# x kept on chip in six slots to the end of its step, and a plain store of the sum

## The chip, the cores and the metric

The kernel runs on one core of one Trainium2 chip. The metric is the device time of one execution in microseconds (us). Before the change three runs took 735.03, 735.21 and 736.41 us; the median is 735.21 us.

## The reference, cut to what matters

x has 128 graphs of 128 nodes and 256 features; adj is one matrix of 128 x 128 for all of them. Two layers, each with a normalisation in front and a residual sum behind:

```python
h = jnp.maximum(_layernorm(x, axis=-1), 0.0)
x = x + _L0_gnn_ref(h, adj, adj, L0_gnn_b)      # one number for each graph and node
h = jnp.maximum(_layernorm(x, axis=-1), 0.0)
x = x + _L1_gnn_ref(h, ...)                     # masked attention with 8 heads
...
o = o @ w_proj + b_proj
ln = (o - mu) * jax.lax.rsqrt(var + LN_EPS) * ln_gamma + ln_beta
return o + ln
```

The first layer adds to each row of x one number (the maximum over a row of a product with adj), so the second normalisation of that row is the first one again, and the kernel normalises x once. The output is x + that number + o + ln. With mu and rstd of o, the kernel computes the last part as (o - mu) * (1 + gamma * rstd) + (mu + number) + beta + x.

## The kernel before, in words

**Steps and passes.** Four graphs (G = 4) make a step; there are 32 steps. A group of four graphs g is worked on over several steps of one software pipeline: x of g is loaded, normalised and split into two f16 parts (`h_parts`), these are transposed by DMA (`hT`), in step g TensorE does queries, keys, values, the first layer and the scores, in step g+1 the transposed scores, the exponentials and the first half of the weighted values, in step g+2 the rest: second half of the values, division by the sums (`spread`), output projection (`project_o`), the normalisation of o and the final sum.

**Order.** Each engine has its own order of work, written out by hand as a list of letters and numbers (ORDER for the steady steps, FIRST for step 0, LAST for what is left after step 31; a + means one step later). Each engine works through its list in order; semaphores hold it where it needs another engine's result. Nothing is scheduled at run time. The letters that matter here:

- TensorE: `Q0 Y0 Y1 Y2 Y3 E0 Q1 R0 Q2 R1 K0 S0 O0 Q3 L0 O1 N1 E1 O2 L1 V0 O3 K1 S1 P0 P1 P2 P3 V1 M0`. Q is the projection to queries and keys (L352), Y and P the values (L456 and, for the sums, L459), E the transposed scores (L424, L434), R `spread` (L471), K and N the masks (L373), S the scores (L395), O `project_o` (L486), L the first layer (L334), V the value projection (L364), M the transpose of the maxima (L405). O of graph b waits for the low part of o of graph b, which GpSimd makes.
- VectorE: `I0 Q0 I1 I2 O0 Q1 O1 Q2 S0 S1 S2 S3 Q3 B0 L0 X0 X1 L1 B1 B2 B3 G0 S4 S5 S6 S7 U0 F0 M0 F1 F2 F3`. I is `invert_sums` (L737 reciprocal, L740, L741, L745 for `rpair`, which R0 on TensorE waits for), O `scale_o` (L754, from which ScalarE makes `oT_hi`, L609), S row maxima (L718), F `finish`: two operations for each of two graphs, L776 then L785, all with both tensor inputs in on-chip memory.
- GpSimd: `C0 H0 H1 C1 H2 H3 C2 C3 X0 N0 W0 W1 W2 W3 K0 D0 D1`. C is `o_low` (L901) of a graph of g = t-2, H is `h_low` (L895) of a graph of group t+1 (only while there is a next group), X `invert_std_x` (L883 to L888), N `normalise_o` (L907 to L913), W `widen` (L925), K `keep_l0` (L918), D `store` (L939).
- SyncE: `X0 T0 C0`. X is `load_x` (L266; four loads of 128 KB, each waiting for a row maximum of the step), T the DMA transpose of the next group's `h_parts` (L282), C `copy_x` (L252).

**x and the output.** x has three slots on chip (SLOTS = 3). A slot is free once ScalarE has made h from it, so x is no longer on chip when the sum of its group is formed. Therefore SyncE copies x in memory to the output (`copy_x`, four DMAs a step), VectorE forms the rest of the sum in `y_sb`, with beta, and GpSimd's DMA adds it to the output in memory (`store`, `accum_op=ALU.add`, two halves a step), after the copies have landed. Only for the last group is x still there: there GpSimd adds beta to x on chip (`add_beta`, L932), VectorE adds that instead of beta, and SyncE stores the result plainly (`store_last`, L258).

Of the kernel before, what the change touches and what calls it, by code (L numbers as in the profile page):

```python
# [30 lines left out]
G = 4  # L31
# [10 lines left out]
SC_SLOTS = 4  # L42
ROW_TILES = 4
SLOTS = 3
SUM_SEL = 2.0 ** -8
ROW_SEL = 2.0 ** -8
OS = WS * ROW_SEL / SUM_SEL
# [7 lines left out]
def build(nc, x, adj, bias0, w_qkv, w_proj, b_proj, gamma, beta, out):  # L55
# [3 lines left out]
    with ExitStack() as ctx:  # L59
# [6 lines left out]
        def sem(name):  # L66
            return ctx.enter_context(nc.semaphore(name))
# [25 lines left out]
        wp_lo = sb("wp_lo", [P, DC, D], F16)  # L93
        mhalf = sb("mhalf", [P, G])

        x_sb = sb("x_sb", [P, SLOTS, G, D])
        y_sb = sb("y_sb", [P, G, D])
        st1 = sb("st1", [P, G, 6])
        mv1 = sb("mv1", [P, G, 2])
# [99 lines left out]
        norm2 = sem("norm2")  # L199
        w2_ready = sem("w2_ready")  # L200
        tw_ready = sem("tw_ready")
        copied = sem("copied")
        y_ready = sem("y_ready")
        stored = sem("stored")
        xb_ready = sem("xb_ready")
        last_stored = sem("last_stored")
        mask_psum = sem("mask_psum")
        mask_ready = sem("mask_ready")
        pool_zero = sem("pool_zero")
# [27 lines left out]
        @block.sync  # L237
        def _(sp):
            nc.sync.dma_start(x_sb[:, 0], xg[0]).then_inc(x_loaded, 16 * G)
            nc.sync.dma_start(adj_sb[:], adj).then_inc(adj_load, 16)  # L240
            nc.sync.dma_start(w_sb[:], w_qkv.rearrange("(c p) n -> p c n", p=P)).then_inc(core_load, 16)
            nc.sync.dma_start(wp_sb[:], w_proj.rearrange("(c p) n -> p c n", p=P)).then_inc(c_load, 16)
            nc.sync.dma_start(bias0_sb[:], bias0.rearrange("(p o) -> p o", o=1)).then_inc(c_load, 16)
            for vec, dst in ((gamma, gamma_sb), (beta, beta_sb), (b_proj, bproj_sb)):
                nc.sync.dma_start(dst[:], vec.rearrange("(o d) -> o d", o=1).to_broadcast([P, D])).then_inc(c_load, 16)

            def copy_x(t):

                wait(sp, copied, 16 * G * t)
                for b in range(G):  # L250
                    sp.wait_ge(smax_ready, UNITS * t + HC + b + 1)
                    nc.sync.dma_start(out[G * t + b], x[G * t + b]).then_inc(copied, 16)  # L252

            def store_last(i):

                sp.wait_ge(y_ready, G * (STEPS - 1) + 2 * (i + 1))
                half = slice(2 * i, 2 * i + 2)
                nc.sync.dma_start(og[STEPS - 1][:, half], t_sb[:, half]).then_inc(last_stored, 16)  # L258

            def load_x(t, par):  # L260

                wait(sp, h_ready, G * (t - 2))
                sp.wait_ge(x_loaded, 16 * G * t)
                for b in range(G):
                    wait(sp, smax_ready, UNITS * (t - 3) + b + 1 if t >= 3 else 0)
                    nc.sync.dma_start(x_sb[:, par, b], xg[t][:, b]).then_inc(x_loaded, 16)  # L266

            def first_transposes():
                for part, ready in enumerate((hhi_ready, hlo_ready)):
                    sp.wait_ge(ready, G)  # L270
                    nc.sync.dma_start_transpose(hT[:, 0, part].rearrange("p b c n -> p (b c) n"),
                                                h_parts[:, 0, part].rearrange("p b d -> p (b d)")).then_inc(
                                                    hT_in if part else hT_first, 16)

            def transpose_h(t, par):

                if t == 1:
                    sp.wait_ge(qk_psum, 1)
                wait(sp, v_psum, 2 * (t - 2))
                sp.wait_ge(hhi_ready, G * (t + 1))  # L280
                sp.wait_ge(hlo_ready, G * (t + 1))
                nc.sync.dma_start_transpose(hT[:, par].rearrange("p a b c n -> p (a b c) n"),  # L282
                                            h_parts[:, par].rearrange("p a b d -> p (a b d)")).then_inc(hT_in, 16)

            ORDER = ("X0 T0 C0").split()
            FIRST = ("T0 X0 C0").split()
            LAST = ("D0+ D1+").split()

            def step(t, kind, i, k, a, e, d, prep, norm, load):
                if kind == "C" and prep:  # L290
                    copy_x(t)
                elif kind == "D" and t == STEPS + 1:
                    store_last(i)
                elif kind == "T" and prep:
                    transpose_h(t + 1, (k + 1) % SLOTS)
                elif kind == "X" and load:
                    load_x(t + 3, k)

            load_x(1, 1)
            first_transposes()  # L300
            load_x(2, 2)
            pipeline(step, FIRST, ORDER, LAST)
            sp.wait_ge(last_stored, 32)


        @block.tensor
# [220 lines left out]
        def _(act):  # L527
# [13 lines left out]
            def rectify(t, par, b):  # L541
                if b == 0:
                    act.wait_ge(norm1, 4 * (t + 1))
                    wait(act, hlo_ready, G * t)
                nc.scalar.activation(h_sb[:, b], x_sb[:, par, b], ACT.Relu, bias=shift1[:, par, b:b + 1],  # L545
                                     scale=rstd1[:, par, b:b + 1]).then_inc(h_ready, 1)

            def h_high(t, par, b):
# [131 lines left out]
        def _(dve):  # L680
            nc.vector.memset(mhalf[:], -0.5).then_inc(dve_const, 1)

            def stats_x(t, par):
                dve.wait_ge(x_loaded, 16 * G * (t + 1))
                wait(dve, mv1_ready, G * t)
                for b in range(G):
                    nc.vector.bn_stats(st1[:, b], x_sb[:, par, b]).then_inc(stats1, 1)

            def aggregate_x(t):
                dve.wait_ge(stats1, G * (t + 1))  # L690
# [78 lines left out]
            def finish(g, i):  # L769

                for b in (i // 2 * 2, i // 2 * 2 + 1):
                    if i % 2 == 0:
                        dve.wait_ge(w2_ready, G * g + b + 1)
                        if b == 0:
                            wait(dve, y_ready, G * g)
                        nc.vector.scalar_tensor_tensor(t_sb[:, b], o_sb[:, b], mv2[:, b, 0:1], w2_sb[:, b],  # L776
                                                       ALU.subtract, ALU.mult).then_inc(tw_ready, 1)
                    else:
                        dve.wait_ge(tw_ready, G * g + b + 1)
                        if g == STEPS - 1:  # L780
                            dve.wait_ge(xb_ready, b + 1)
                        elif b == 0:
                            wait(dve, stored, 32 * g)
                        rest = x_sb[:, g % SLOTS, b] if g == STEPS - 1 else beta_sb[:]
                        nc.vector.scalar_tensor_tensor((t_sb if g == STEPS - 1 else y_sb)[:, b], t_sb[:, b], base2[:, b:b + 1], rest,  # L785
                                                       ALU.add, ALU.add).then_inc(y_ready, 1)


# [80 lines left out]
        def _(pool):  # L869
# [57 lines left out]

            def add_beta(g, b):

                if b == 0:  # L930
                    pool.wait_ge(h_ready, G * (g + 1))
                nc.gpsimd.tensor_tensor(x_sb[:, g % SLOTS, b], x_sb[:, g % SLOTS, b], beta_sb[:], ALU.add).then_inc(  # L932
                    xb_ready, 1)

            def store(g, i):
                pool.wait_ge(copied, 16 * G * (g + 1))
                pool.wait_ge(y_ready, G * g + 2 * (i + 1))
                half = slice(2 * i, 2 * i + 2)
                nc.gpsimd.dma_start(og[g][:, half], y_sb[:, half], accum_op=ALU.add).then_inc(stored, 16)  # L939

# [12 lines left out]
                nc.gpsimd.affine_select(out=lo_pick[:], in_=lo_pick[:], compare_op=ALU.not_equal, fill=-1.0, base=-UNITS,  # L955
                                        pattern=[[-HD, HC], [-1, UNITS]], channel_multiplier=1).then_inc(pool_const, 1)

            ORDER = ("C0 H0 H1 C1 H2 H3 C2 C3 X0 N0 W0 W1 W2 W3 K0 D0 D1").split()
            FIRST = ("H0 H1 Z0 H2 H3 X0").split()
            LAST = ("C0 B0+ C1 B1+ C2 C3 N0 W0 W1 W2 C0+ W3 C1+ C2+ C3+ K0 D0 D1 N0+ W0+ W1+ W2+ W3+ B2+ B3+").split()  # L960

            def step(t, kind, i, k, a, e, d, prep, norm, load):
                if kind == "C" and d:
                    o_low(t - 2, i)
                elif kind == "X" and norm:
                    invert_std_x(t + 2, (k + 2) % SLOTS)
                elif kind == "H" and prep:
                    h_low(t + 1, (k + 1) % SLOTS, i)
                elif kind == "Z":
                    later_constants()  # L970
                elif kind == "N" and d:
                    normalise_o(t - 2)
                elif kind == "K" and e:
                    keep_l0(t - 1, (k + 2) % SLOTS)
                elif kind == "W" and d:
                    widen(t - 2, i)
                elif kind == "D" and d:
                    store(t - 2, i)
                elif kind == "B":
                    add_beta(t - 2, i)  # L980

            pool.wait_ge(dve_const, 1)
# [5 lines left out]
            nc.gpsimd.memset(lo_pick[:], 0.0).then_inc(pool_zero, 1)  # L988
            invert_std_x(1, 1)
            pipeline(step, FIRST, ORDER, LAST)  # L990
            pool.wait_ge(stored, 32 * (STEPS - 1))


# [18 lines left out]
```

## Time and profile before

| | us |
|---|---|
| median of the runs shown | 735.21 |
| profiled execution, own time | 733.13 |
| its span, first to last instruction | 731.3 |
| TensorE busy | 693.2 (95%) |
| VectorE busy | 612.1 (84%) |
| ScalarE busy | 581.3 (79%) |
| GpSimd busy | 432.6 (59%) |

In the rows, PE is TensorE, PEld its weight loads, DVE VectorE, ACT ScalarE, POOL GpSimd and SP SyncE; "q" behind a name is that engine's sequencer, which waits and issues DMAs. L486 is line 486 of the kernel. A busy share is an average over the span; what sets the time is read from the chain of waits, which goes back from the last instruction to what released each one. Times in a timeline are microseconds from the start of the span. Spans on GpSimd are rough; the time from one start to the next is the better measure there.

### The profile page before, as it was taken

The page shows a single profiled execution, that of the slowest core. Times are in us where ns is not written, and L with a number is a line of the kernel's source. Part 1 is how long each engine was busy: PE and PEld are TensorE (multiplying, and loading weights), DVE is VectorE, ACT ScalarE, POOL GpSimd, SP SyncE. Part 2 cuts the span into 40 slices and gives each one's busy share as a digit, 9 for nine tenths or more (in the row PEclk, how much of TensorE's full clock was granted, in tenths as well). Part 3 has the DMA queues.
Part 4 walks back from the last instruction along what each step waited for, and adds up shares of the span by engine and source line. Part 5 has one row for each costly group of instructions (what it writes and reads, how often), then busy time and mean ns, then how long its engine had stood idle before and what let it go on. Part 6 is the DMA issues. An engine that isn't in the chain of part 4 may idle for free.

```text
span 731.3 us, 36762 instructions
## 1 busy us (share of the span) xinstructions
PE 693.2 (95%) x15639; PEld 480.1 (66%) x15639; DVE 612.1 (84%) x1483; ACT 581.3 (79%) x1287; POOL 432.6 (59%) x754
## 2 busy tenths in 40 slices
PE   5889999999999999999999999999999999999962
PEld 2457666777666677766666766666776766767651
DVE  3658888888889888988988888988898888888756
ACT  4678888888888888888888787888888888887761
POOL 5425566566656756665675655666575656555446
PEclk9999999999999999999999999999999999999995
DMA  7343654655655456566544556645645564554223
GB/s 190 95 89 78 101 97 93 107 103 104 99 109 109 91 98 103 104 101 106 116 87 81 116 105 90 118 97 86 115 97 111 96 111 89 90 84 67 31 32 58
DMA packets 107779, 70.47 MB, mean 96 GB/s; under 512 B 71840, under 2 KB 105376, under 8 KB 105632
## 3 DMA queue, kind: packets, MB, share of 16 engines
q1 hardware_dynamic: 90752, 51.86, 32.9%
q0 software_dynamic: 16864, 16.26, 18.5%
q8 instruction: 124, 2.03, 1.1%
q14 instruction: 39, 0.32, 0.1%
HBM read 34.54 MB, written 33.03 MB: 92 GB/s over the span
## 4 chain that ended last, share of the span: by engine, by line
PE 91%; ACT 2%; DVE 2%; POOL 2%; issue 2%; DMA 0%; SPq 0%; DVEq 0%; POOLq 0%; ACTq 0%
PE a_ps L352 22%; PE a_ps L364 12%; PE sum_ps L486 12%; PE pv_ps L456 9%; PE sum_ps L459 8%; PE sc_ps L424 7%; PE sc_ps L395 7%; PE a_ps L334 5%; PE sc_ps L373 5%; PE pv_ps L471 2%; PE sc_ps L434 2%; ACT p_sb L596 1%; PE a_ps L486 1%; DVE t_sb L776 1%; DVE smax L718 1%
## 5 line engine op out<-in xcount | busy, mean ns | idle before, releaser
L596 ACT ACTIVATE p_sb<-sc_ps 128x512 f32<-128x512 f32 x256 | 142.8, 603 | 29.2 <-PE sc_ps L434 26.6
L718 DVE TENSOR_REDUCE smax<-sc_ps 128x4 f32<-128x512 f32 x256 | 158.4, 681 | 1.9 <-PE sc_ps L395 1.8
L901 POOL TENSOR_TENSOR oT_lo<-oT,oT_hi 128x256 f16<-128x256 f32 x128 | 85.7, 681 | 91.5 <-ACT oT_hi L609 91.5
L352 PE MATMUL a_ps<-hT,w_hi 128*128 128x512 f16 x512 | 131.7, 380 | 4.2 <-DMA hT<-h_parts 2.7
L456 PE MATMUL pv_ps<-p_sb,v_sb 128*32 128x128 f32 x2048 | 105.0, 276 | 1.1 <-ACT pv_sb L602 1.0
L459 PE MATMUL sum_ps<-p_sb,sel_sum 128*32 128x128 f32 x2048 | 103.8, 273 | 0.0
L588 ACT ACTIVATE sc_ps<-mask_n 128x512 f32<-128x512 bf16 x128 | 76.4, 601 | 31.8 <-DVE smax L718 31.8
L939 POOL DMA_DIRECT2D out<-y_sb x62 | 75.5, 1217 | 42.9 <-DMA out<-in_x 27.2
L706 DVE TENSOR_TENSOR qk_lo<-a_ps,qk_hi 128x512 f16<-128x512 f32 x128 | 86.1, 674 | 17.4 <-ACT qk_hi L577 16.6
L895 POOL TENSOR_TENSOR h_parts<-h_sb,h_parts 128x256 f16<-128x256 f32 x128 | 84.8, 686 | 20.3 <-ACT h_parts L553 17.4
L545 ACT ACTIVATE h_sb<-x_sb,shift,rstd 128x256 f32<-128x256 f32 x128 | 78.3, 614 | 6.6 <-POOL shift L888 6.6
L577 ACT ACTIVATE qk_hi<-a_ps 128x512 f16<-128x512 f32 x128 | 77.5, 606 | 4.4 <-PE a_ps L352 4.4
L364 PE MATMUL a_ps<-w_hi,hT 128*128 128x256 f16 x512 | 77.1, 273 | 0.0
L760 DVE BATCH_NORM_STATS2 st<-o_sb 128x6 f32<-128x256 f32 x128 | 51.1, 418 | 30.4 <-ACT o_sb L615 30.4
L352 PE MATMUL a_ps<-hT,w_lo 128*128 128x512 f16 x256 | 76.1, 379 | 0.0
L615 ACT ACTIVATE o_sb<-sum_ps 128x256 f32<-128x256 f32 x120 | 46.0, 383 | 36.9 <-PE sum_ps L486 32.5
L925 POOL TENSOR_SCALAR w_sb<-gamma_sb,rstd 128x256 f32<-128x256 f32 x128 | 71.8, 577 | 3.3
L352 PEld LDWEIGHTS a_ps<-hT,w_hi 128*128 128x128 f16 x512 | 45.8, 98 | 40.0 <-issue 3.1
L754 DVE TENSOR_TENSOR oT<-pv_ps,pv_sb 128x512 f32<-128x512 f32 x64 | 44.3, 692 | 30.7 <-PE pv_ps L471 30.7
L456 PEld LDWEIGHTS pv_ps<-p_sb,v_sb 128*32 128x32 f32 x2048 | 56.8, 109 | 17.7 <-issue 14.4
L776 DVE SCALAR_TENSOR_TENSOR t_sb<-o_sb,mv,w_sb 128x256 f32<-128x256 f32 x128 | 62.5, 528 | 2.4 <-POOL w_sb L925 2.4
L459 PEld LDWEIGHTS sum_ps<-p_sb,sel_sum 128*32 128x32 f32 x2048 | 62.1, 110 | 0.0
(116 smaller groups left out, 1679.1 us busy)
## 6 DMA issues: line engine op xcount, KB each, us to landing
x_sb<-in_x SPq DMA_DIRECT2D x124, 128.0 KB
out<-in_x SPq DMA_DIRECT2D x124, 128.0 KB, 2.6
out<-y_sb POOLq DMA_DIRECT2D x62, 256.0 KB, 4.6
w_sb<-in_L_gnn_w_qkv SPq DMA_DIRECT2D x1, 768.0 KB, 7.3
hT<-h_parts SPq DMA_TRANSPOSE x33, 5.4
x_sb<-in_x SPq DMA_DIRECT2D x1, 512.0 KB
out<-t_sb SPq DMA_DIRECT2D x2, 256.0 KB, 2.2
wp_sb<-in_L_gnn_w_proj SPq DMA_DIRECT2D x1, 256.0 KB, 5.2
```

Source lines behind the costliest of these rows:

```text
L352: mm = nc.tensor.matmul(a_ps[c % 2][:].rearrange("p (b n) -> p b n", b=G), w[:, dc, col:col + P], hT[:, par, part, :, dc], start=(k == 0), ...
L364: mm = nc.tensor.matmul(a_ps[i][:, bb * D:(bb + 1) * D], hT[:, par, part, 2 * i + bb, dc], w[:, dc, 2 * D:3 * D], start=(k == 0), stop=(k ...
L456: nc.tensor.matmul(pv_ps[HD * i:HD * (i + 1), u % PAIR], v_sb[:, par, b, HD * h:HD * (h + 1)], p_sb[:, j, i, b], start=True, stop=True)
L459: mm = nc.tensor.matmul(sum_ps[HD * i:HD * (i + 1), 0], sel_sum[:, u], p_sb[:, j, i, b], start=False, stop=True, skip_group_check=True)
L486: mm = nc.tensor.matmul(o_ps(g, b), o[:, b, j], w[:, j], start=False, stop=True, skip_group_check=True)
L545: nc.scalar.activation(h_sb[:, b], x_sb[:, par, b], ACT.Relu, bias=shift1[:, par, b:b + 1], scale=rstd1[:, par, b:b + 1]).then_inc(h_ready, 1)
L577: nc.scalar.activation(qk_hi[:, t % 2, c // 2, c % 2].rearrange("p b n -> p (b n)"), a_ps[c % 2][:], ACT.Copy).then_inc(qkhi_ready, 1)
L596: nc.scalar.activation(p_sb[:, j, i], sc_ps[i][:], ACT.Exp, scale=SCALE).then_inc(p_ready, 1)
L706: nc.vector.tensor_tensor(qk_lo[:, t % 2, c // 2, c % 2].rearrange("p b n -> p (b n)"), a_ps[c % 2][:], qk_hi[:, t % 2, c // 2, c % 2].rea ...
L718: nc.vector.tensor_reduce(smax[:, i, 0, j], sc_ps[i][:], AX.X, ALU.max).then_inc(smax_ready, 1)
L895: nc.gpsimd.tensor_tensor(h_parts[:, par, 1, b], h_sb[:, b], h_parts[:, par, 0, b], ALU.subtract).then_inc(hlo_ready, 1)
L901: nc.gpsimd.tensor_tensor(oT_lo[:, b], oT[:, b], oT_hi[:, b], ALU.subtract).then_inc(olo_ready, 1)
```

## The change: what it does

x gets six slots on chip and stays there until its sum is stored. GpSimd adds beta to it in place, one operation for each graph, in step g+2 (B0 to B3 in its list). VectorE's second operation of `finish` takes x with beta where it took beta. The sum is stored plainly by SyncE, in two halves, one step later (D0 and D1 ahead of the loads in its list). The copy in memory, GpSimd's accumulating stores and the special case of the last group go. A load now waits until the sum of the group that had its slot is formed; `finish` waits for the stores of the group before in all steps; the transpose stands behind the stores and the loads on SyncE.

```diff
--- before.py
+++ after.py
@@
 SLOTS = 3
+X_SLOTS = 6
@@
-        x_sb = sb("x_sb", [P, SLOTS, G, D])
+        x_sb = sb("x_sb", [P, X_SLOTS, G, D])
...
@@ -244,26 +243,19 @@
             for vec, dst in ((gamma, gamma_sb), (beta, beta_sb), (b_proj, bproj_sb)):
                 nc.sync.dma_start(dst[:], vec.rearrange("(o d) -> o d", o=1).to_broadcast([P, D])).then_inc(c_load, 16)
 
-            def copy_x(t):
-
-                wait(sp, copied, 16 * G * t)
-                for b in range(G):
-                    sp.wait_ge(smax_ready, UNITS * t + HC + b + 1)
-                    nc.sync.dma_start(out[G * t + b], x[G * t + b]).then_inc(copied, 16)
-
-            def store_last(i):
-
-                sp.wait_ge(y_ready, G * (STEPS - 1) + 2 * (i + 1))
+            def store(g, i):
+
+                sp.wait_ge(y_ready, G * g + 2 * (i + 1))
                 half = slice(2 * i, 2 * i + 2)
-                nc.sync.dma_start(og[STEPS - 1][:, half], t_sb[:, half]).then_inc(last_stored, 16)
-
-            def load_x(t, par):
-
-                wait(sp, h_ready, G * (t - 2))
+                nc.sync.dma_start(og[g][:, half], y_sb[:, half]).then_inc(stored, 16)
+
+            def load_x(t):
+
+                wait(sp, y_ready, G * (t - X_SLOTS + 1))
                 sp.wait_ge(x_loaded, 16 * G * t)
                 for b in range(G):
                     wait(sp, smax_ready, UNITS * (t - 3) + b + 1 if t >= 3 else 0)
-                    nc.sync.dma_start(x_sb[:, par, b], xg[t][:, b]).then_inc(x_loaded, 16)
+                    nc.sync.dma_start(x_sb[:, t % X_SLOTS, b], xg[t][:, b]).then_inc(x_loaded, 16)
 
             def first_transposes():
                 for part, ready in enumerate((hhi_ready, hlo_ready)):
@@ -282,25 +274,23 @@
                 nc.sync.dma_start_transpose(hT[:, par].rearrange("p a b c n -> p (a b c) n"),
                                             h_parts[:, par].rearrange("p a b d -> p (a b d)")).then_inc(hT_in, 16)
 
-            ORDER = ("X0 T0 C0").split()
-            FIRST = ("T0 X0 C0").split()
-            LAST = ("D0+ D1+").split()
+            ORDER = ("D0 D1 X0 T0").split()
+            FIRST = ("T0 X0").split()
+            LAST = ("D0 D1 D0+ D1+ D0++ D1++").split()
 
             def step(t, kind, i, k, a, e, d, prep, norm, load):
-                if kind == "C" and prep:
-                    copy_x(t)
-                elif kind == "D" and t == STEPS + 1:
-                    store_last(i)
+                if kind == "D" and t >= 3:
+                    store(t - 3, i)
                 elif kind == "T" and prep:
                     transpose_h(t + 1, (k + 1) % SLOTS)
                 elif kind == "X" and load:
-                    load_x(t + 3, k)
-
-            load_x(1, 1)
+                    load_x(t + 3)
+
+            load_x(1)
             first_transposes()
-            load_x(2, 2)
+            load_x(2)
             pipeline(step, FIRST, ORDER, LAST)
-            sp.wait_ge(last_stored, 32)
+            sp.wait_ge(stored, 32 * STEPS)
 
 
         @block.tensor
...
...
@@ -777,12 +767,10 @@
                                                        ALU.subtract, ALU.mult).then_inc(tw_ready, 1)
                     else:
                         dve.wait_ge(tw_ready, G * g + b + 1)
-                        if g == STEPS - 1:
-                            dve.wait_ge(xb_ready, b + 1)
-                        elif b == 0:
+                        dve.wait_ge(xb_ready, G * g + b + 1)
+                        if b == 0:
                             wait(dve, stored, 32 * g)
-                        rest = x_sb[:, g % SLOTS, b] if g == STEPS - 1 else beta_sb[:]
-                        nc.vector.scalar_tensor_tensor((t_sb if g == STEPS - 1 else y_sb)[:, b], t_sb[:, b], base2[:, b:b + 1], rest,
+                        nc.vector.scalar_tensor_tensor(y_sb[:, b], t_sb[:, b], base2[:, b:b + 1], x_sb[:, g % X_SLOTS, b],
                                                        ALU.add, ALU.add).then_inc(y_ready, 1)
 
 
@@ -927,16 +915,12 @@
 
             def add_beta(g, b):
 
+                if g == 0 and b == 0:
+                    pool.wait_ge(c_load, 16 * 5)
                 if b == 0:
                     pool.wait_ge(h_ready, G * (g + 1))
-                nc.gpsimd.tensor_tensor(x_sb[:, g % SLOTS, b], x_sb[:, g % SLOTS, b], beta_sb[:], ALU.add).then_inc(
+                nc.gpsimd.tensor_tensor(x_sb[:, g % X_SLOTS, b], x_sb[:, g % X_SLOTS, b], beta_sb[:], ALU.add).then_inc(
                     xb_ready, 1)
-
-            def store(g, i):
-                pool.wait_ge(copied, 16 * G * (g + 1))
-                pool.wait_ge(y_ready, G * g + 2 * (i + 1))
-                half = slice(2 * i, 2 * i + 2)
-                nc.gpsimd.dma_start(og[g][:, half], y_sb[:, half], accum_op=ALU.add).then_inc(stored, 16)
 
 
 
@@ -955,9 +939,10 @@
                 nc.gpsimd.affine_select(out=lo_pick[:], in_=lo_pick[:], compare_op=ALU.not_equal, fill=-1.0, base=-UNITS,
                                         pattern=[[-HD, HC], [-1, UNITS]], channel_multiplier=1).then_inc(pool_const, 1)
 
-            ORDER = ("C0 H0 H1 C1 H2 H3 C2 C3 X0 N0 W0 W1 W2 W3 K0 D0 D1").split()
+            ORDER = ("B0 C0 B1 H0 H1 C1 B2 B3 H2 H3 C2 C3 X0 N0 W0 W1 W2 W3 K0").split()
             FIRST = ("H0 H1 Z0 H2 H3 X0").split()
-            LAST = ("C0 B0+ C1 B1+ C2 C3 N0 W0 W1 W2 C0+ W3 C1+ C2+ C3+ K0 D0 D1 N0+ W0+ W1+ W2+ W3+ B2+ B3+").split()
+            LAST = ("B0 B1 C0 B2 C1 B3 B0+ B1+ C2 C3 B2+ B3+ N0 W0 W1 W2 C0+ W3 C1+ C2+ C3+ K0 N0+ W0+ W1+ "
+                  "W2+ W3+").split()
 
             def step(t, kind, i, k, a, e, d, prep, norm, load):
                 if kind == "C" and d:
@@ -974,9 +959,7 @@
                     keep_l0(t - 1, (k + 2) % SLOTS)
                 elif kind == "W" and d:
                     widen(t - 2, i)
-                elif kind == "D" and d:
-                    store(t - 2, i)
-                elif kind == "B":
+                elif kind == "B" and d:
                     add_beta(t - 2, i)
 
             pool.wait_ge(dve_const, 1)
@@ -988,7 +971,6 @@
             nc.gpsimd.memset(lo_pick[:], 0.0).then_inc(pool_zero, 1)
             invert_std_x(1, 1)
             pipeline(step, FIRST, ORDER, LAST)
-            pool.wait_ge(stored, 32 * (STEPS - 1))
 
 
 # ---- launch: one core; inputs and outputs as the reference has them ----
```

Left out are the semaphores that come and go, and two places (ScalarE's `rectify` and VectorE's `stats_x`) where the slot of x is now `t % X_SLOTS`.

## Rows read from the trace of the kernel before

**Rows 1.** Page, chain that ended last: shares of the span by engine.

```profile
PE 91%; ACT 2%; DVE 2%; POOL 2%; issue 2%; DMA 0%; SPq 0%; DVEq 0%; POOLq 0%; ACTq 0%
```

**Rows 2.** Chain of waits in order of time: start us, length us, piece.

```profile
72.94 1.29 PE a_ps L352 x6
...
350.43 1.29 PE a_ps L352 x6
...
371.61 1.29 PE a_ps L352 x6
...
672.38 1.30 PE a_ps L352 x6
```

**Rows 3.** Timeline of GpSimd: start us, us, engine, line, operation, [idle before].

```profile
351.20 0.41 POOL L918 TENSOR_SCALAR l_kept<-l 128x4 f32<-128x4 f32 x1
352.49 1.23 POOL L939 DMA_DIRECT2D out<-y_sb  x1 [0.89 <-DMA out<-in_x]
...
357.82 0.67 POOL L901 TENSOR_TENSOR oT_lo<-oT,oT_hi 128x256 f16<-128x256 f32 x1 [2.54 <-ACT oT_hi L609]
...
359.71 0.66 POOL L901 TENSOR_TENSOR oT_lo<-oT,oT_hi 128x256 f16<-128x256 f32 x1
360.51 1.30 POOL L895 TENSOR_TENSOR h_parts<-h_sb,h_parts 128x256 f16<-128x256 f32 x2
361.77 1.30 POOL L901 TENSOR_TENSOR oT_lo<-oT,oT_hi 128x256 f16<-128x256 f32 x2
365.52 0.20 POOL L883 TENSOR_SCALAR ve<-mv 128x4 f32<-128x4 f32 x1 [2.45 <-DVE mv L693]
```

**Rows 4.** Page, DMA queues: packets, MB, share of 16 engines.

```profile
q0 software_dynamic: 16864, 16.26, 18.5%
```

**Rows 5.** Timeline of GpSimd after the last steady step.

```profile
701.08 0.72 POOL L932 TENSOR_TENSOR x_sb<-x_sb,beta_sb 128x256 f32<-128x256 f32 x1
701.76 0.66 POOL L901 TENSOR_TENSOR oT_lo<-oT,oT_hi 128x256 f16<-128x256 f32 x1
```

**Rows 6.** Timeline of TensorE, the step at 350.

```profile
355.89 0.40 PE L471 MATMUL pv_ps<-rpair,sel_row 128*128 128x128 f16 x4
...
361.49 0.38 PE L486 MATMUL sum_ps<-wp_hi,oT_hi 128*128 128x256 f16 x2
...
363.61 0.39 PE L486 MATMUL sum_ps<-wp_hi,oT_hi 128*128 128x256 f16 x2
...
366.23 0.38 PE L486 MATMUL sum_ps<-wp_hi,oT_hi 128*128 128x256 f16 x2
```

**Rows 7.** Timeline of VectorE, the step at 350.

```profile
351.07 0.87 DVE L785 SCALAR_TENSOR_TENSOR y_sb<-t_sb,base,beta_sb 128x256 f32<-128x256 f32 x2
...
352.65 0.88 DVE L785 SCALAR_TENSOR_TENSOR y_sb<-t_sb,base,beta_sb 128x256 f32<-128x256 f32 x2
353.68 0.96 DVE L737 RECIPROCAL rsum<-sum_ps 128x128 f32<-128x128 f32 x1
...
355.56 0.27 DVE L745 SCALAR_TENSOR_TENSOR rpair<-rsum,lo_rows 128x128 f16<-128x128 f16 x1
```

**Rows 8.** Timeline of GpSimd, the two adds at the end.

```profile
725.52 1.75 POOL L932 TENSOR_TENSOR x_sb<-x_sb,beta_sb 128x256 f32<-128x256 f32 x2
```

**Rows 9.** Timeline of VectorE beside them.

```profile
725.13 1.56 DVE L785 SCALAR_TENSOR_TENSOR t_sb<-t_sb,base,x_sb 128x256 f32<-128x256 f32 x2
726.61 1.34 DVE L776 SCALAR_TENSOR_TENSOR t_sb<-o_sb,mv,w_sb 128x256 f32<-128x256 f32 x2
```

**Rows 10.** Timeline of SyncE: issues of DMAs, the step at 350.

```profile
359.93 2.06 SPq L266 DMA_DIRECT2D x_sb<-in_x  x4
362.10 1.81 SPq L282 DMA_TRANSPOSE hT<-h_parts  x1
```

**Rows 11.** DMA issues: engine, operation, count, KB each, median us to landing.

```profile
hT<-h_parts SPq DMA_TRANSPOSE x33, 5.4
...
out<-t_sb SPq DMA_DIRECT2D x2, 256.0 KB, 2.2
```

More of the change, by code:

```diff
@@ L201, in build @@
         tw_ready = sem("tw_ready")
-        copied = sem("copied")
         y_ready = sem("y_ready")
@@ L205, in build @@
         xb_ready = sem("xb_ready")
-        last_stored = sem("last_stored")
         mask_psum = sem("mask_psum")
@@ L544, in rectify @@
                     wait(act, hlo_ready, G * t)
-                nc.scalar.activation(h_sb[:, b], x_sb[:, par, b], ACT.Relu, bias=shift1[:, par, b:b + 1],
+                nc.scalar.activation(h_sb[:, b], x_sb[:, t % X_SLOTS, b], ACT.Relu, bias=shift1[:, par, b:b + 1],
                                      scale=rstd1[:, par, b:b + 1]).then_inc(h_ready, 1)
@@ L686, in stats_x @@
                 for b in range(G):
-                    nc.vector.bn_stats(st1[:, b], x_sb[:, par, b]).then_inc(stats1, 1)
+                    nc.vector.bn_stats(st1[:, b], x_sb[:, t % X_SLOTS, b]).then_inc(stats1, 1)
             def aggregate_x(t):
```

## The prediction

> **What bounds the kernel now.** I read the page's chain of waits first: 91% of the span on it is TensorE, 2% "issue", and every other engine 2% or less [rows 1]. Read in order of time, the chain is a clockwork: the first matmuls of two successive steps (L352) stand at 350.43 and 371.61, so a step is 21.18 us, and TensorE goes from piece to piece in it. From the step at 72.94 to the one at 672.38 there are 28 steps in 599.44 us; 28 x 21.18 is 593.04, so 6.4 us are irregular [rows 2]. So no other engine has to become shorter: a change can gain only those 6.4 us and something at the two ends, but it loses whatever it puts in front of a TensorE wait in each of some 30 steps. I therefore went on to the timelines of GpSimd, TensorE and VectorE over the step at 350, and asked how much slack each hand-over to TensorE has.
>
> **What is removed.** GpSimd issues two accumulating stores a step (L939, the first from 352.49 to 353.72), and then waits 2.54 us for ScalarE before its first o_low (L901) at 357.82 [rows 3]. That idle time is why their removal gains nothing on GpSimd's queue: what is late next there is ScalarE's oT_hi, and it comes no earlier. SyncE's copies (L252) release nobody but those stores. In traffic, the software queue (16.26 MB, 18.5% of the DMA engines' time [rows 4]) goes, and plain stores of as much take the place of the copies. That may ease the 6.4 us, if they are instructions fetched late past busy DMA engines, which the chain's "issue" leaves open. Bounds: 0 and -6.4 us. I take half, -3.2, since a good part of that traffic goes and a good part stays.
>
> **What is added: four adds a step on GpSimd, three of them ahead of a hand-over.** The trace has this operation at its end, on the same tiles: L932. Undisturbed, from the add at 701.08 to the next operation at 701.76 is 0.68 us [rows 5]. Now place it in the step at 350. GpSimd's new order is B0 C0 B1 H0 H1 C1 B2 B3 H2 H3 C2 C3 (B add, C o_low, H h_low). B0 starts when keep_l0 (L918) ends, at 351.61, and is over long before C0 at 357.82, which still waits for ScalarE. Behind C0 nothing waits but H2: C1 started at 359.71 and lasts 0.67 like C0, so H2 at 360.51 had about 0.14 idle before it [rows 3]. Hence:
> - C1 is later by one add: it ended at 360.38, now 361.06. TensorE's O1 starts at 361.49 [rows 6]. Still early, cost 0.
> - C2 is later by three adds less that gap: 3 x 0.68 - 0.14 = 1.90. It ended at 361.77 + 0.67 = 362.44, now 364.34. TensorE's O2 (L486, next in its order behind E1) starts at 363.61 [rows 6]. A waiting matmul starts 0.06 after its releaser's end (rpair ends at 355.56 + 0.27 = 355.83 [rows 7], L471 starts at 355.89 [rows 6]). So O2 starts at 364.40, 0.79 late. Queued behind it on TensorE are L1, V0, O3 and the next mask and scores: all the rest of the step.
> - C3 ended at 363.07 and now ends at 364.97; O3 would start at 366.23 + 0.79: early enough. GpSimd's next operation (L883) had to wait until 365.52 for VectorE [rows 3], so the lateness on GpSimd ends there and does not grow from step to step.
>
> H2 and H3 stand ahead of C2 in steps 2 to 30, so 29 steps pay: 29 x 0.79 = 22.9 us. Bounds: if an add is as short as the f16 subtraction (H2 and H3, 1.30 for two [rows 3], 0.64 apart), the stall is 3 x 0.64 - 0.14 - 1.11 = 0.67, where 1.11 is the slack, 363.61 - 0.06 - 362.44; if it is as slow as the two adds at the very end (1.75 for two [rows 8], 0.87 each) it is 1.36. I take 0.79: the slow adds ran beside VectorE's L776 and L785 with both inputs in on-chip memory, and B1 to B3 run beside VectorE's products, maxima and statistics, as the add at 0.68 did beside none of the former.
>
> **B0 against VectorE.** B0 falls on just those operations: finish (L785, L776) runs from 351.07 to 353.53, and the reciprocal L737, which opens the chain to rpair, starts at 353.68, 0.15 later; rpair ends at 355.83 [rows 7] and TensorE takes it at 355.89, so that hand-over has no slack. What an add costs VectorE is seen at the end: pairs of these operations take 0.87 and 0.88 undisturbed [rows 7], but 1.56 and 1.34 beside two adds [rows 8, 9], 1.15 us more for two adds, 0.575 for one. One B0 then delays L737 by 0.575 - 0.15 = 0.425, and TensorE's R0 with it, in steps 3 to 31: 29 x 0.425 = 12.3 us. Bounds: 0 (they don't meet), and 0.68 - 0.15 = 0.53 a step if VectorE stands still for the whole add. A gain is excluded: the pair at 351.07, before GpSimd's DMA work, takes as long as that at 352.65 beside it [rows 3, 7], so removing that work speeds nothing here. I take 0.425, from the rows with the same two operations. It adds to O2's stall: R0 opens the chain to C0 (rpair, L754, oT_hi, C0), so a late R0 moves C0 and O2 alike.
> The Trainium skill, "SBUF — State Buffer", section "Who interferes with whom", says that a VectorE instruction with two SBUF inputs and a GpSimd instruction that reads SBUF exclude each other, the later one blocking until the first is done. The trace agrees in kind, and its 0.575 is near to a whole add; with the whole add the sum below is 29 x 0.105 = 3.0 us higher.
>
> **The rest, at nothing.** SyncE's stores: y of step t-3 is complete at 353.53 of step t [rows 7], and SyncE's loads begin at 359.93 [rows 10], so 6 us cover two issues; without that cover the loads and the transpose behind them would be late. The transpose moves from 362.10 to about 363.75, after H3; with 5.4 us to landing [rows 11] it is there at 369.2 and needed at the next step's L352, 371.44 or later: over 2 us of cover, and each microsecond beyond them would cost TensorE one. The loads keep their place, as they still wait for the row maxima. The wait of finish on `stored` looks back a whole step, and a store lands in 2.2 us [rows 11]. At the end, B0 and B1 of the last pass meet finish (+1.15, passed on by R0 to O0), while the last finish no longer meets B2 and B3 (-1.15): zero.
>
> **Sum.** The profiled execution took 733.13 us (span 731.3 and 1.8 around it); + 22.9 + 12.3 - 3.2 = 765.1. The median of the runs shown, 735.21, is 2.1 above the profiled one: 767.2, say 767. In the rivals I start from 735.2.
>
> **Rivals.**
> - VectorE isn't delayed: B0 slips between its operations, and only O2 stalls: 735.2 + 22.9 - 3.2 = 755. For it: one add only, and 0.15 of slack. Against: finish is back to back for 2.5 us.
> - Full exclusion: VectorE stands still for all of B0: 770. For it: 0.575 is a mean of two. Against: it is a mean of just this meeting.
> - The adds are slow everywhere, 0.87: 735.2 + 29 x (1.36 + 0.425) - 3.2 = 784. Against: the add at 701.08 is not [rows 5].
> - The other side, faster: C2 still arrives in time, and the lighter traffic removes all of the irregular time: 735.2 - 6.4 = 729. It decides at 1.11 us of lateness, that is adds of (1.11 + 0.14) / 3 = 0.42 us or less. For it: GpSimd has much idle time in a step, 2.54 us before C0 alone. Against: that idle time lies ahead of C0, where only B0 stands, and no add in the trace is near 0.42.
> - No change that can be told: lateness just inside that slack, and the traffic of no matter: 735.
>
> **How the numbers follow.** The forecast has 0.48 (760 to 773), full exclusion 0.14, O2 alone 0.17, slow adds 0.08, faster 0.07, no change 0.06. A change under 0.2% (1.5 us) can't be told from none. So slower has 0.87, same 0.06, faster 0.07. Low is 749: O2 alone with the least stall is 735.2 + 29 x 0.67 - 3.2 = 751, and with 2 us more of the irregular time regained 749. High is 780: full exclusion with nothing regained is 773, and beyond it two thirds of the way to slow adds.
>
> **What would show it.** Each step 1.2 us longer (22.4). In TensorE's waits a new large row, L486 waiting for GpSimd's oT_lo (L901), about 29 times 0.8; L471 waiting for rpair 0.4 longer each time; L785 and L776 longer on the mean in the steady steps; adds 0.68 apart on GpSimd. The prediction is wrong if steps stay at 21.2, if C2 ends before E1 does, or if TensorE waits for the transposes instead.

## The result, and the profile after

The changed kernel takes 762.81 us (median; 762.38 to 764.35) beside 735.12 us for the kernel before on the same chip: a ratio of 1.0383, 95% interval 1.036 to 1.0405, that is 27.7 us slower. The forecast was 767, in a range of 749 to 780. The span of the profiled execution went from 731.3 to 760.6 us, 29.3 more.

The page of the changed kernel, its span and its chain by engine (compare [rows 1]):

```profile
span 760.6 us, 36764 instructions
...
PE 61%; DVE 22%; issue 10%; ACT 3%; POOL 1%; DMA 1%; SPq 1%; DVEq 0%; POOLq 0%; ACTq 0%
```

TensorE no longer fills the chain: VectorE holds a fifth of it, and "issue" went from 2 to 10%. TensorE's busy time is nearly as before (699.3 us), so it waits. Where it waits is in its waits (first line) and its timeline over a step (the rest; the number in brackets is idle time before the instruction):

```profile
PE sum_ps L476 <- issue: 20.5, 29, 0.8
```

```profile
353.73 0.38 PE L476 MATMUL sum_ps<-wp_hi,oT_hi 128*128 128x256 f16 x2
...
356.60 0.38 PE L476 MATMUL sum_ps<-wp_hi,oT_hi 128*128 128x256 f16 x2 [0.68 <-issue]
...
370.27 0.40 PE L461 MATMUL pv_ps<-rpair,sel_row 128*128 128x128 f16 x4
```

L476 is `project_o` (L486 before). From O1 to O2 it was 2.12 us [rows 6]; here it is 2.87, and the idle time stands before O2, 29 times. The profile calls it "issue" and not a wait for GpSimd. GpSimd's own timeline of the step, and the next step's B0, say what it is (compare [rows 3]):

```profile
350.00 0.67 POOL L889 TENSOR_TENSOR oT_lo<-oT,oT_hi 128x256 f16<-128x256 f32 x1 [5.44 <-ACT oT_hi L599]
350.63 0.73 POOL L922 TENSOR_TENSOR x_sb<-x_sb,beta_sb 128x256 f32<-128x256 f32 x1
351.31 1.29 POOL L883 TENSOR_TENSOR h_parts<-h_sb,h_parts 128x256 f16<-128x256 f32 x2
352.57 0.67 POOL L889 TENSOR_TENSOR oT_lo<-oT,oT_hi 128x256 f16<-128x256 f32 x1
353.20 1.41 POOL L922 TENSOR_TENSOR x_sb<-x_sb,beta_sb 128x256 f32<-128x256 f32 x2
354.57 1.30 POOL L883 TENSOR_TENSOR h_parts<-h_sb,h_parts 128x256 f16<-128x256 f32 x2
355.83 1.29 POOL L889 TENSOR_TENSOR oT_lo<-oT,oT_hi 128x256 f16<-128x256 f32 x2
357.75 0.20 POOL L871 TENSOR_SCALAR ve<-mv 128x4 f32<-128x4 f32 x1 [0.63 <-DVE mv L683]
...
365.71 0.97 POOL L922 TENSOR_TENSOR x_sb<-x_sb,beta_sb 128x256 f32<-128x256 f32 x1
```

C2, the first of the pair at 355.83, ends at 355.83 + 0.67 = 356.50, and O2 starts at 356.60. GpSimd was idle 5.44 us before C0 and is idle again at 357.75; only in between is it late. B0, at 365.71, takes 0.97 where B1 takes 0.73, and this is VectorE beside it (compare [rows 7]):

```profile
365.22 0.87 DVE L773 SCALAR_TENSOR_TENSOR y_sb<-t_sb,base,x_sb 128x256 f32<-128x256 f32 x2
366.01 1.35 DVE L766 SCALAR_TENSOR_TENSOR t_sb<-o_sb,mv,w_sb 128x256 f32<-128x256 f32 x2
367.29 0.87 DVE L773 SCALAR_TENSOR_TENSOR y_sb<-t_sb,base,x_sb 128x256 f32<-128x256 f32 x2
368.08 0.94 DVE L727 RECIPROCAL rsum<-sum_ps 128x128 f32<-128x128 f32 x1
...
369.94 0.27 DVE L735 SCALAR_TENSOR_TENSOR rpair<-rsum,lo_rows 128x128 f16<-128x128 f16 x1
```

The pair that meets B0 takes 1.35 instead of 0.87: 0.48 more. The reciprocal and rpair come later by what slack doesn't swallow, and R0 (370.27 above) starts 0.06 after rpair ends. In the kernel before the reciprocal doesn't wait for finish: it starts 0.07 after the end of the last sums that TensorE makes for it (L459), and VectorE stands idle for 0.15 until then. That idle time is slack. SyncE has room, as forecast: the transpose now stands alone at 355.95 and lands in 4.3 us at the median (5.4 before [rows 11]):

```profile
352.11 2.06 SPq L258 DMA_DIRECT2D x_sb<-in_x  x4
355.95 1.84 SPq L274 DMA_TRANSPOSE hT<-h_parts  x1
366.12 2.46 SPq L250 DMA_DIRECT2D out<-y_sb  x2
```

### The profile page after: what moved, and what is told of

Same layout as the page of the kernel before. It is cut to its first block, busy times and chain, and to the rows that moved or that the text cites. A ratio compares the mean times of both kernels' runs of the same rounds, so it can differ in the third digit from the quotient of the medians.

```text
span 760.6 us, 36764 instructions
## 1 busy us (share of the span) xinstructions
PE 699.3 (92%) x15639; PEld 481.3 (63%) x15639; DVE 624.8 (82%) x1483; ACT 583.9 (77%) x1287; POOL 447.1 (59%) x816
## 2 busy tenths in 40 slices
DMA packets 103811, 54.21 MB, mean 71 GB/s; under 512 B 69856, under 2 KB 103392, under 8 KB 103648
## 4 chain that ended last, share of the span: by engine, by line
PE 61%; DVE 22%; issue 10%; ACT 3%; POOL 1%; DMA 1%; SPq 1%; DVEq 0%; POOLq 0%; ACTq 0%
PE a_ps L342 14%; PE sum_ps L476 11%; PE a_ps L354 8%; DVE smax L708 6%; PE a_ps L324 5%; DVE t_sb L766 5%; PE sc_ps L385 5%; PE sc_ps L414 4%; DVE y_sb L773 4%; PE sc_ps L363 4%; PE pv_ps L446 3%; PE sum_ps L449 3%; DVE rsum L727 3%; PE pv_ps L461 2%; PE sc_ps L424 1%
## 5 line engine op out<-in xcount | busy, mean ns | idle before, releaser
L922 POOL TENSOR_TENSOR x_sb<-x_sb,beta_sb 128x256 f32<-128x256 f32 x128 | 98.5, 781 | 0.0
L766 DVE SCALAR_TENSOR_TENSOR t_sb<-o_sb,mv,w_sb 128x256 f32<-128x256 f32 x128 | 75.0, 624 | 2.4 <-POOL w_sb L913 2.3
L476 PE MATMUL sum_ps<-wp_hi,oT_hi 128*128 128x256 f16 x240 | 46.0, 273 | 20.5 <-issue 20.5
```

What stands on the lines that cost most here:

```text
L476: mm = nc.tensor.matmul(o_ps(g, b), o[:, b, j], w[:, j], start=False, stop=True, skip_group_check=True)
L922: nc.gpsimd.tensor_tensor(x_sb[:, g % X_SLOTS, b], x_sb[:, g % X_SLOTS, b], beta_sb[:], ALU.add).then_inc(xb_ready, 1)
```

## The experiments

Theory A: the whole loss is GpSimd's order, as O2's wait for C2 and as R0's wait for a reciprocal that B0 delays. Rival S: it comes with SyncE's stores, loads and transposes. Rival D: an add costs wherever it stands. The table puts the runs side by side; step, R0 (counted from the first matmul of the step) and O1 to O2 are taken from TensorE's timeline in each trace, the usual value of the undisturbed steps.

| kernel | us | before, same chip | step | R0 | O1 to O2 |
|---|---|---|---|---|---|
| before | 735.1 | | 21.18 | 5.63 | 2.12 |
| changed | 762.8 | 735.1 | 22.13 | 5.85 | 2.87 |
| e1, adds behind C3 | 732.5 | 733.5 | 21.16 | 5.61 | 2.12 |
| e2, B0 behind C0 | 756.5 | 733.5 | 21.97 | 5.61 | 2.94 |
| e3, only B0 early | 738.2 | 733.5 | 21.41 | 5.86 | 2.12 |
| e4, adds first | 775.8 | 733.5 | 22.84 | 7.29 | 2.12 |
| e5, adds alone | 774.8 | 734.6 | 22.71 | 6.43 | 2.87 |
| e8, memsets first | 732.0 | 734.6 | 21.16 | 5.61 | 2.12 |
| e9, one-input reads first | 738.6 | 736.0 | 21.48 | 5.93 | 2.12 |

**e1: all adds behind C3.**

```diff
-ORDER = ("B0 C0 B1 H0 H1 C1 B2 B3 H2 H3 C2 C3 X0 N0 W0 W1 W2 W3 K0").split()
+ORDER = ("C0 H0 H1 C1 H2 H3 C2 C3 B0 B1 B2 B3 X0 N0 W0 W1 W2 W3 K0").split()
```

> All four adds behind C3 on GpSimd (C0 H0 H1 C1 H2 H3 C2 C3 B0 B1 B2 B3 X0), the rest of the change as it is. Theory A (the time is lost in GpSimd's order: O2 waits for C2, R0 for a reciprocal that B0 delays): both waits go, steps return from 22.13 to 21.18 us, 762.8 - 28 = 735, within 2 us. Rival S (the loss comes with SyncE's stores, later transposes and loads): nothing of that is touched, 760 to 763. Rival D (an add costs TensorE wherever it stands, through the port that VectorE and GpSimd share): half or more stays, 748 to 760.

Measured 732.49 us, ratio to the kernel before 0.9984 (0.9968 to 1.0). The loss is gone with the stores, loads and transposes untouched: S falls, and D with it, since the same four adds cost nothing here. This also settles what the "issue" before O2 was, a wait for C2: with the adds behind C3 it is no row of TensorE's waits any more. GpSimd's timeline around the adds:

```profile
278.01 1.31 POOL L889 TENSOR_TENSOR oT_lo<-oT,oT_hi 128x256 f16<-128x256 f32 x2
279.27 2.80 POOL L922 TENSOR_TENSOR x_sb<-x_sb,beta_sb 128x256 f32<-128x256 f32 x4
282.15 0.20 POOL L871 TENSOR_SCALAR ve<-mv 128x4 f32<-128x4 f32 x1
```

The adds are 0.70 each and fill the time that GpSimd spent waiting for VectorE.

**e2: B0 kept away from finish; e3: B0 alone ahead of C0.**

```diff
+ORDER = ("C0 B0 H0 H1 C1 B1 B2 H2 H3 C2 C3 B3 X0 N0 W0 W1 W2 W3 K0").split()   # e2
+ORDER = ("B0 C0 H0 H1 C1 H2 H3 C2 C3 B1 B2 B3 X0 N0 W0 W1 W2 W3 K0").split()   # e3
```

> Only B0 is kept away from VectorE's finish: C0 B0 H0 H1 C1 B1 B2 H2 H3 C2 C3 B3, so still three adds stand between C0 and C2. Theory A: O2's stall of 0.75 a step stays, R0's 0.22 goes: 762.8 - 29 x 0.22 = 756.4. Rival: R0's lateness in the changed kernel has another cause (stores, heavier ScalarE): 762 to 763. Rival S: 762 to 763 too.

> B0 alone stays ahead of C0, B1 B2 B3 go behind C3. Theory A: O2's stall goes, R0's 0.22 a step stays: 762.8 - 29 x 0.75 = 741. Rival S: 760 to 763. If R0 was late only because O2's stall shifted GpSimd against VectorE: 735.

Measured 756.47 and 738.24 us. e2 has only O2's wait, e3 only R0's, and each is what the table shows for it: in e2 29 x 0.82 = 23.8 us against 24.0 between e2 and e1, in e3 29 x 0.25 = 7.3 us against 5.8 between e3 and e1. That e2 met the expected 756.4 is partly luck: O2's wait grew by 0.07 a step against the changed kernel, and on this chip the kernel before is 1.65 us faster. e3 came out 3 us better than expected. The irregular time makes up for that, which is what the 28 steps of [rows 2] take above 28 usual ones: 3.8 us in e3, beside 5.7 in e1 and 7.5 in the changed kernel. In one step late in both runs (at 607 us in e1, at 611 in e3), a pause of 0.53 stands before the same matmul, and R0 then stands at 6.35 and 6.34, although it usually stands 0.25 later in e3: that much of the pause falls into time in which TensorE waits at R0 anyway.

**e4: all adds first.**

```diff
+ORDER = ("B0 B1 B2 B3 C0 H0 H1 C1 H2 H3 C2 C3 X0 N0 W0 W1 W2 W3 K0").split()
```

> All four adds ahead of C0, in GpSimd's idle time, so that they run on into VectorE's finish: O2's stall goes. Theory A with exclusion (each add that meets finish delays it by about 0.48): three or four of them meet it as finish grows longer, finish ends 1.4 to 1.9 later, R0 1.2 to 1.7 later in each step: 735 + 29 x (1.2 to 1.7) = 770 to 784. Rival (only the first meeting costs something, later adds slip between): 741. Rival (idle time is free): 735.

Measured 775.84 us. GpSimd's and VectorE's timelines, in the same step:

```profile
348.83 3.59 POOL L922 TENSOR_TENSOR x_sb<-x_sb,beta_sb 128x256 f32<-128x256 f32 x4
```

```profile
349.12 1.84 DVE L766 SCALAR_TENSOR_TENSOR t_sb<-o_sb,mv,w_sb 128x256 f32<-128x256 f32 x2
350.89 1.82 DVE L773 SCALAR_TENSOR_TENSOR y_sb<-t_sb,base,x_sb 128x256 f32<-128x256 f32 x2
```

The two engines take turns: the four operations that meet the four adds take twice their time. Finish ends 1.92 us later in its step than in e1, 0.48 for each add, and R0 stands 1.68 later, 29 x 1.68 = 49 us, of which the irregular time gives back 5.4 (0.3 is left of it). 7 us of idle time on GpSimd were there, and using them cost 43 us.

**e5: the adds alone, in the kernel before.**

```diff
+ORDER = ("A0 C0 A1 H0 H1 C1 A2 A3 H2 H3 C2 C3 X0 N0 W0 W1 W2 W3 K0 D0 D1").split()
+nc.gpsimd.tensor_tensor(extra[:, b], gamma_sb[:], beta_sb[:], ALU.add)          # A
```

> The kernel before, with its copies and accumulating stores, and four further adds of 128x256 f32 a step (gamma + beta into a spare tile; they change no result) at the places that the change gives them: A0 C0 A1 H0 H1 C1 A2 A3 H2 H3 C2 C3. Theory A (GpSimd's order alone makes the loss): O2 stalls 0.75 a step as in the changed kernel, 733.5 + 22 = 755. A0 follows the second store at about 355.3, not finish; there it may meet L745 (rpair), which has two on-chip inputs too, so up to 0.4 a step on R0 may come on top, 755 to 766. Rival S (the loss comes with SyncE's stores, loads and transposes): 733 to 735.

Measured 774.78 us. O2's wait is there, 2.87 as in the changed kernel, with copies and accumulating stores in place: the adds alone make it. Above the expected 755 to 766 it lies by another meeting. GpSimd, then VectorE:

```profile
350.94 1.20 POOL L946 DMA_DIRECT2D out<-y_sb  x1 [0.35 <-issue]
351.70 1.20 POOL L940 TENSOR_TENSOR extra<-gamma_sb,beta_sb 128x256 f32<-128x256 f32 x1
```

```profile
351.96 1.04 DVE L741 CAST rsum<-rsum 128x128 f16<-128x128 f32 x1
353.05 0.27 DVE L742 MEMSET sum_ps<- 128x256 f32 x1
```

Behind the second store the add meets not finish but the cast of the sums, which takes 1.04 us instead of the 0.23 that it takes in the kernel before: it stands still until the add is over, and R0 is 0.80 late. The cast has one input only, so two inputs are not what it takes. The Trainium skill, "SBUF — State Buffer", section "Who interferes with whom", lists casts among the operations that can, under conditions, take the port pair shared with GpSimd; the trace agrees, with 0.8 us.

**e8 and e9: other work of GpSimd beside finish.** Both are e1 with four further operations ahead of C0, which change no result.

```diff
+nc.gpsimd.memset(extra[:, b], 0.0)                                              # e8, 128x640 f32
+nc.gpsimd.tensor_scalar(extra[:, b, 0:D], gamma_sb[:], 2.0, 1.0, ALU.mult, ALU.add)   # e9
```

> As the kernel with all adds behind C3, with four memsets of 128x640 f32 (they only write, some 0.7 us each) ahead of C0, beside VectorE's finish, into a spare tile. Theory R (an add delays finish because both read on-chip memory): no delay, steps 21.16, 732.5. Rival W (any work of GpSimd there delays finish): 0.48 for each that meets it, as in the kernel with all adds first: steps 22 to 22.8, 755 to 776.

> As the kernel with memsets ahead of C0, but each of the four is a multiply-add of gamma (128x256 f32, like w2: it reads one on-chip tensor and writes a spare tile; 0.48 to 0.58 us each by the rows of L913). Theory R (what stops finish is that GpSimd reads on-chip memory at all): each of three or four that meet finish costs it 0.25 to 0.3, finish ends 0.8 to 1.1 later, R0 0.6 to 0.9 later, 732 + 29 x (0.6 to 0.9) = 749 to 758. Rival (it takes two reading operands on GpSimd, as the adds have): no delay, 732.

Measured 732.02 and 738.57 us. The groups of GpSimd's extra work and of finish from 100 to 600 us, first e8, then e9 (count, busy us, mean ns):

```profile
L930 POOL MEMSET extra<- 128x640 f32 x92 | 54.0, 627 | 0.0
L767 DVE SCALAR_TENSOR_TENSOR t_sb<-o_sb,mv,w_sb 128x256 f32<-128x256 f32 x92 | 43.8, 516 | 0.1
L774 DVE SCALAR_TENSOR_TENSOR y_sb<-t_sb,base,x_sb 128x256 f32<-128x256 f32 x92 | 40.2, 478 | 0.0
```

```profile
L932 POOL TENSOR_SCALAR extra<-gamma_sb 128x256 f32<-128x256 f32 x92 | 51.4, 582 | 0.0
L767 DVE SCALAR_TENSOR_TENSOR t_sb<-o_sb,mv,w_sb 128x256 f32<-128x256 f32 x92 | 50.2, 584 | 0.1
L774 DVE SCALAR_TENSOR_TENSOR y_sb<-t_sb,base,x_sb 128x256 f32<-128x256 f32 x92 | 46.4, 545 | 0.0
```

Memsets of 0.63 us cost finish nothing; operations that read one tensor raise its two means by 68 and 67 ns, which is 0.54 us a step over its eight operations. It falls on the four that meet GpSimd's (0.61 to 0.62 instead of 0.48; the first ones, ahead of them, keep their 0.48), so each of the four reads costs 0.14. So it is GpSimd's reading that stops VectorE, which the same section of the Trainium skill says too. Both forecasts for e9 missed: one-input reads do delay finish, but cost half of what I expected, and R0 moved by 0.32 only, what 0.54 leaves behind the slack of 0.22.

**e7: small stores, and the irregular time.**

```diff
-nc.sync.dma_start(og[g][:, half], y_sb[:, half]).then_inc(stored, 16)
+nc.sync.dma_start(og[g][:, half, 0:16], y_sb[:, half, 0:16]).then_inc(stored, 16)
```

> As the kernel with all adds behind C3, but each store moves only 16 of the 256 columns of y (the rest of the output is left out), so the traffic falls by 15.7 MB. For the 6 us of irregular time: theory I (they are at fixed places of TensorE's instructions, since the gaps stand at the same matmul numbers, 1227, 5626, 9522, 13418, in all kernels): unchanged, 5 to 6 us, 732 to 733. Rival T (traffic of data delays them, as the prediction allowed): 2 us or more less, 730.

Measured 731.02 us, 1.0 below e8 on the same chip; its end, from the last step's first matmul on, is 1.7 shorter (57.8 beside 59.5 us), so the time alone, between the two forecasts, decides nothing. The traffic fell to 38.48 MB, from 54.21 in the changed kernel and 70.47 in the kernel before, and the irregular time over the same 28 steps is 6.9, 7.5 and 6.4 us; in e1, e8 and e6, which move 54 MB like the changed kernel, it is 5.7, 6.0 and 6.7. So it does not shrink with that traffic, and rival T falls. Where it sits, in the chain of e7 and in the timeline of the changed kernel:

```profile
270.18 0.16 PE sc_ps L424 x9
270.33 0.46 issue
270.79 0.29 PE sc_ps L424 x7
```

```profile
279.00 0.33 PE L424 MATMUL sc_ps<-crow,ms_sel 32*128 32x128 f16 x9
280.06 0.29 PE L424 MATMUL sc_ps<-crow,ms_sel 32*128 32x128 f16 x7 [0.74 <-issue]
```

The pause is between the ninth and the tenth of these sixteen matmuls in the same step of both kernels. Counted from the start, pauses stand before the same matmuls (numbers 1227, 5626, 9522, 13418) in the kernel before, the changed one, e1 and e7, of 0.25 to 0.8 us. Others come and go: before number 8516 only the changed kernel and e2 pause. So the places belong to TensorE's program, but not every place costs in every run.

The traces also tell what goes with them. On the DMA queue q8, which the page calls "instruction", each execution has 124 transfers of 16 KB. In steps 3 to 30 of all eleven traces, leaving out TensorE's waits at R0 and O2, there are 85 pauses of 0.15 us or more, before eleven matmuls, and 83 of them end 2.2 to 3.0 us after such a transfer began. Where that transfer began 3.1 us or more ahead of one of these matmuls, there is no pause but for the other two, both before number 8639. Number 5123 had 4.9 us in the kernel before and no pause, and 2.6 us in the changed kernel and a pause of 0.70. So instructions that are fetched late are the likely cause. That they are is not shown, as no run moved such a transfer, nor is what made some of them late.

**e6: the last passes too.** e1 with `LAST = ("C0 B0 C1 B1 C2 C3 B2 B3 B0+ B1+ B2+ B3+ N0 ...")`.

> As the kernel with all adds behind C3, and in the last passes too GpSimd's adds go behind C (C0 B0 C1 B1 C2 C3 B2 B3 B0+ B1+ B2+ B3+ N0). Theory A: the adds B0 and B1 of the first last pass no longer meet finish, R0 comes 1 us earlier, and TensorE's clock, which was granted at 0.55 behind that gap in the changed kernel (730 to 733 us), stays at 1: 732.5 - 1 to - 1.5 = 731 to 731.5, 2 us under the kernel before. Rival (the end has another limit, the chain over finish and the last store): 732.5.

Measured 732.19 us, ratio 0.9962 (0.9949 to 0.9976) to the kernel before. e8, with the last passes as they were, has 732.02 on the same chip: the new order of the end gained nothing, and the rival holds. Nor did the clock stay up, in a stretch of e6 behind one, from 698 to 701 us, in which TensorE was busy for 1.73 of 3.00 us:

```profile
701.00:704.00 3.00, 3.00 (x24) 2.07 (x16) 0.69 (x1) 2.29 (x5) 1.87 (x3) 0.50 0.02 5
```

The granted clock is the 0.50, the lower of the two levels (1.2 GHz). The kernel before had the same 1.73 us from 698 to 701, and its clock stayed at 1.00 from 701 to 704; so the expectation that the gap decides this isn't borne out, and what does is open. e6 is a version that beats both kernels, the changed one by 30 us and the one before by 2.4. Of the 2.4, its steps of 21.16 instead of 21.18 give 0.6; where the rest comes from isn't settled.

## Why the prediction came out as it did

- **O2's wait: right, and well sized.** Forecast 29 x 0.79 = 22.9; measured 29 x 0.75 = 21.7, 29 times in TensorE's waits. Three adds, 0.69 apart, put C2 1.88 later against C0 (forecast 1.90). e1 and e2 show it alone. The forecast row "L486 waiting for GpSimd's oT_lo" did not appear under this name: the profile put it down to "issue".
- **R0's wait: the mechanism right, the size wrong by half.** Forecast 29 x 0.425 = 12.3. Measured: R0 stands 0.22 later in its step, and of the step's 0.95 the 0.20 that O2 leaves are R0's, 29 x 0.20 = 5.8. Two terms were off. An add costs finish 0.48 and not 0.575: the pair with 1.56 us in [rows 9] also met the last `widen`, since in the changed kernel, where no add stands there, that pair still takes 1.09 (at 755.37, below). And the slack ahead of the reciprocal is 0.22 and not 0.15: where the reciprocal has to wait for finish, L727 starts 0.08 before the reported end of finish's last operation (367.29 + 0.87 = 368.16), so the gap of 0.15 in [rows 7], which was a wait for TensorE's sums, was not all there was.
- **The irregular time: this step failed.** Forecast -3.2, half of it, for the lighter traffic; measured +1.1 (7.5 after 6.4), and e7 shows that the traffic doesn't set it. So it is partly luck that the sum came near, since two errors cancel: 6.5 too much at R0, 4.3 too little here.
- **The ends: zero forecast, 0.8 measured**, from the last step's first matmul to the end of the span (59.1 us before, 59.9 after); 0.2 of it is the last step's R0, counted above. Two things are new there. B0 and B1 met finish, 0.96 more on the pair shown. And O0 ran behind the later R0 at a granted clock of 0.55 on the mean of the stretch shown, most of it at the lower level: its six matmuls took 1.44 us, and 0.81 in the kernel before. (VectorE's timeline, then the stretch of 3 us.)

```profile
723.72 1.83 DVE L766 SCALAR_TENSOR_TENSOR t_sb<-o_sb,mv,w_sb 128x256 f32<-128x256 f32 x2
...
755.37 1.09 DVE L773 SCALAR_TENSOR_TENSOR y_sb<-t_sb,base,x_sb 128x256 f32<-128x256 f32 x2
```

```profile
730.00:733.00 3.00, 2.57 (x27) 1.83 (x16) 0.43 (x1) 2.38 (x6) 3.00 (x5) 0.55 0.02 5
```

  How much of the 0.8 is whose is not settled: e6 has the lower clock at O0 without the meeting, e8 the meeting without the lower clock (0.82 for O0), and both ends take 59.5 us.

- **The rest: nothing, as forecast.** Stores, loads and transposes hold up nobody that matters; e1 has them all and is not slower than the kernel before.
- **The rivals.** Slow adds and no meeting with finish fell, as did the faster side. Full exclusion was too much by the size of the stall (0.48 of 0.68 for an add), though the cast of e5 was held for a whole add.

## What to carry to other kernels

When one engine is busy nine tenths of the time, a helper engine's idle share says nothing about what new work on it costs: place each new instruction in the helper's order, and compare its length with the slack of the next hand-over to the busy engine. Against e1, the same four adds cost 6, 24, 30 or 43 us here (e3, e2, the changed kernel, e4), by their place alone. Idle time of GpSimd beside VectorE's two-input operations is not free either; the free place here was behind C3, GpSimd's last hand-over to TensorE in the step.

## What the runs showed of the hardware

GpSimd's adds and VectorE's two-input operations took turns, 0.48 us for each add on VectorE's side and 0.2 us on GpSimd's (0.97 instead of 0.73); GpSimd's memsets beside them cost nothing, its one-input reads 0.14 each. A cast of 128x128 with one input stood still for 0.8 us beside an add. TensorE's pauses without a wait came before eleven matmuls of the steady steps, five of them in all eleven traces; they did not shrink with 32 MB less traffic, and 83 of 85 ended 2.2 to 3.0 us after a 16 KB transfer on the queue called "instruction" began. In e4 the irregular time is 0.3 us over 28 steps though its pauses are there (0.97 before number 1227, 0.79 before 5626): TensorE waited behind them anyway.
